# A two-pass quantised matmul kernel: condition weights loaded on half the partitions, and other pairs computed with W as the weights

## Chip, cores and metric

The kernel runs on one core of one Trainium2 chip. The metric is the device time of one execution in microseconds (us), the median of several runs. Before the change it is 345.73 us (three runs, 345.34 to 346.18).

## What is computed

The input x has 128 batches of 64 channels by 1024 positions. Each batch has a condition (0 to 15) that picks a 64x64 matrix. The result of that first product is quantised with one scale for the whole tensor, multiplied by a quantised 1024x1024 weight, scaled back, and added to x with a bias.

```python
W = weights[condition]                       # 128 matrices of 64x64
y = jnp.einsum('bct,bcd->bdt', x, W)
input_scale = jnp.maximum(jnp.max(jnp.abs(y)) / 448.0, 1e-12)
y_q = jnp.round(jnp.clip(y / input_scale, -448.0, 448.0))
weight_q = ...                               # the same for the 1024x1024 weight
out = jnp.einsum('bsi,oi->bso', y_q, weight_q) * (input_scale * weight_scale) + bias
return x + out
```

The scale needs the largest |y| of all batches, so no second product can start before the last y is known. That makes two passes.

## The kernel before

**Pairs.** Two batches (2 x 64 channels = 128 rows) make a pair; there are 64 pairs, 0 to 63. A pair's x is a 128x1024 tile of 512 KB.

**First pass, y.** For each pair TensorE computes y into PSUM, ScalarE copies it to a slot in SBUF (line 564), and VectorE takes its largest absolute value (line 623). Pairs 53, 54 and 63 stay in PSUM and are not copied; pair 62 is reduced straight from PSUM. There are two ways to compute y:

- *x as the weights* (line 475): eight 128x128 blocks of x are loaded as weights, one after the other, and the pair's two 64x64 matrices, laid as a block diagonal in `w_sel`, are streamed through. The result has positions on the partitions, as the second product wants it. In the profile each of these fp32 products counts as two, so a pair is 16 matmuls of line 475.
- *W as the weights* (line 467, the pairs in the list `flipped`): the 64x64 matrices are the weights and x is streamed, in four products on quarters of the array (8 in the profile). The result has channels on the partitions, so it must be transposed in the second pass by a DMA. Such a pair's x comes from `x_half`, the same bytes in another order.

GpSimd fills `w_sel` (four pairs at a time) and `w_pair` (five pairs) from `w_all`, the table of all 16 matrices (line 387). `w_all` must be there on all 128 partitions: channels of a pair's first batch read partitions 0 to 63, those of its second batch partitions 64 to 127.

**Order in the first pass.** SyncE issues all x loads from one queue: first `cond_w` (the table, line 299), x of pairs 0 to 7, and then x of pair p + 8 when y of pair p is done (line 303). Between them stand eight loads of the 1024x1024 weight and twelve spills of y to DRAM; the loads of x and all of these share the DMA engines. TensorE may start pair p only when the ScalarE copy of pair p - 2 has left its PSUM buffer, when x of p has landed, and when its matrices are selected (`y_of`, line 455). GpSimd also rounds the big weight beside pairs 36 to 51, and VectorE clips it at lines 641 to 646.

**Between the passes.** VectorE reduces the last pairs, TensorE spreads the maximum to all partitions, VectorE makes the scale, and the rounding of the first y starts the second pass.

**Second pass.** For step n = 0 to 63, in the order of the list `order`: ScalarE rounds y (line 570), VectorE clips it (line 666), TensorE does 16 matmuls of 128x512 (line 500), and VectorE adds bias and x (lines 676 and 683). SyncE loads x again and stores the result, after a planner's list (`second_pass_slots`) of which slot comes free when. A flipped pair is rounded eight steps ahead (line 591), transposed by a DMA that ScalarE issues six steps ahead (line 596), and used from its slot. The flipped pairs stand at fixed steps of the order, every fifth.

**Before any of it** TensorE runs 10 unused products (line 483) while the first data arrive.

Of the kernel before, what the change touches and what calls it, by code (L numbers as in the profile page):

```python
# [12 lines left out]
P = 128  # L13
# [5 lines left out]
SLOTS = 49  # L19
# [4 lines left out]
def adaln_ffn_kernel(nc: bass.Bass, x, x_half, cond, cond_w, ffn_wt, ffn_b, out):  # L24
# [5 lines left out]
    B, C, T = x.shape  # L30
    D = C
    NCOND = cond_w.shape[1] // D
    _, O = ffn_wt.shape
    PAIRS = B * C // P
# [12 lines left out]
    LAST = PAIRS - RING  # L47
    PLACED = LAST - 3
    IN_PSUM = (PLACED, PLACED + 1, PAIRS - 1)
    LATE_SPILLS = (50, 51)  # L50
    spilled = [13, 17, 21, 22, 26, 29, 30, 33, 35, 38, 39, 42, *LATE_SPILLS]
    flipped = [PLACED - 5, PLACED - 1] + list(range(LAST - 1, PAIRS - 2))
    copied = [p for p in range(PAIRS) if p not in IN_PSUM]
    kept = [p for p in copied if p not in spilled and p not in flipped]
    N_SPILL = len(spilled)
# [59 lines left out]

    order = [IN_PSUM[0], IN_PSUM[1], kept[0], IN_PSUM[2]] + kept[1:] + spilled
    for k, p in enumerate(flipped):
        order.insert(22 + 5 * k, p)
    flip_steps = [order.index(p) for p in flipped]


# [59 lines left out]
    with ExitStack() as ctx:  # L181
# [3 lines left out]
        def sem(name):  # L185
            return ctx.enter_context(nc.semaphore(name))

        slots = sb("slots", [P, SLOTS + 1, T], F32)
        w_qt = sb("w_qt", [P, TC, O], F16)
        w_sel = sb("w_sel", [P, SELS, P], F32)  # L190
        x_q = sb("x_q", [P, 2, T], I16)
        cond_in = sb("cond_in", [1, B], I32)
# [9 lines left out]
        w_all = slots[:, SLOTS, :].rearrange("p (k d) -> p k d", k=NCOND)  # L202
# [40 lines left out]
        s_cond = sem("cond_ready")  # L243
        s_wcond = sem("cond_w_loaded")
# [6 lines left out]
        s_zero = sem("consts_zeroed")  # L251
        s_ones = sem("ones_ready")
        s_const = sem("consts_ready")
        s_sel = sem("w_sel_ready")
        s_bias = sem("bias_loaded")
        s_chain = sem("dve_chain")
        s_part = sem("max_of_each_partition")
# [25 lines left out]
        def _(sp):  # L283
# [12 lines left out]
                j = spilled.index(p)  # L296
                sp.dma_start(y_dram[j * P:(j + 1) * P, :], slots[:, y_slot(p), :]).then_inc(s_spill[j % TRANSIT], 16)

            sp.dma_start(slots[:, SLOTS, :], cond_w).then_inc(s_wcond, 16)  # L299
            for p in range(RING):  # L300
                load_x(p)
            for p in range(LAST - 1):
# [58 lines left out]
        @block.gpsimd  # L361
        def _(pool):
            pool.memset(w_sel[:, :, :], 0.0).then_inc(s_zero, 1)
            pool.memset(ident, 0.0).then_inc(s_zero, 1)
            pool.wait_ge(s_zero, 2)
            pool.affine_select(out=ident, in_=ident, compare_op=ALU.not_equal, fill=1.0, base=0,
                               pattern=[[-1, P]], channel_multiplier=1).then_inc(s_const, 1)

            def place_w(p, h):

                cols = slice(h * D, (h + 1) * D)
                if p in flipped:
                    return slice(0, P), w_pair[:, flipped.index(p) % FLIP_W, cols]
                rows = slice(h * C, (h + 1) * C)
                return rows, w_sel[rows, p % SELS, cols]

            def indices(pairs):
                _, idx = nc.values_load_multi_w_load_instructions(
                    cond_in[0:1, bass.ds(pairs * 4, 4)], engines=[mybir.EngineType.Pool], min_val=0, max_val=NCOND - 1,
                    skip_runtime_bounds_check_because="cond_in is clamped to the table's range")  # L380
                return idx

            def take(p, idx):

                for h in range(2):
                    rows, place = place_w(p, h)
                    last = pool.tensor_copy(place, w_all[rows, bass.ds(idx[2 * (p % 2) + h], 1), :]  # L387
                                            .rearrange("p a d -> p (a d)"))
                last.then_inc(s_sel, 1)

            def select(group, first=False, chunks=()):


                for q in range(SELS):
                    if q % 2 == 0:
                        idx = indices(group * (SELS // 2) + q // 2)
                    if first and q == 0:
                        pool.wait_ge(s_wcond, 16)
                    pool.wait_ge(s_y, group * SELS + (RING - SELS + q + 1))
                    p = group * SELS + q  # L400
                    if chunks and (p in flipped or p - 1 in flipped):
                        pool.wait_ge(s_sel, p)
                    take(p if chunks else q, idx)
                    if chunks and q % 2 == 1:
                        pool.wait_ge(s_sel, group * SELS + q + 1)
                        if chunks[0] == 0 and q == 1:
                            pool.wait_ge(s_scal, 1)
                        round_w(chunks[q // 2])
                        pool.wait_ge(s_wint, 1 + chunks[q // 2] + 1)

            def round_w(c):
                pool.wait_ge(s_wint, 1 + c)
                pool.tensor_scalar(w_int(c), w_raw(c), scal[:, 0:1], 0.0, ALU.mult, ALU.add).then_inc(s_wint, 1)  # L413

            pool.wait_ge(s_const, 1)
            pool.wait_ge(s_cond, 17)
            select(0, first=True)
            with pool.Fori(1, W_GROUP) as group:
                select(group)
            pool.sem_inc(s_wint, 1)  # L420
            for k in range(TC // 2):
                select(W_GROUP + k, chunks=(2 * k, 2 * k + 1))
            for p in selected[LAST_SEL:]:
                idx = indices(p // 2)
                done = selected.index(p)
                if (p in flipped) != (selected[done - 1] in flipped):
                    pool.wait_ge(s_sel, done)
                if p in flipped:
                    k = flipped.index(p)
                    if k >= FLIP_W:  # L430
                        pool.wait_ge(s_y, RING + flipped[k - FLIP_W] + 1)
                else:
                    user = max(n for n in range(p) if n % SELS == p % SELS and n not in flipped)
                    pool.wait_ge(s_y, RING + user + 1)
                take(p, idx)

        @block.tensor
        def _(pe):
# [15 lines left out]

            def y_of(p):
                pe.wait_ge(s_sel, selected.index(p) + 1)
                if p in copied or p == PAIRS - 1:
                    pe.wait_ge(s_ycopy, copies(p - 1) + 1)
                elif p == IN_PSUM[0]:
                    pe.wait_ge(s_scal, 1)  # L460
# [18 lines left out]
                last.then_inc(s_y, 1)  # L479

            pe.wait_ge(s_ones, 1)
            for _ in range(10):
                pe.matmul(unread[0][:, 0:P], ones, ones, start=True, stop=True)  # L483
            pe.wait_ge(s_const, 1)
            for p in range(PAIRS - 1):
# [113 lines left out]
        def _(dve):  # L599
# [19 lines left out]
            dve.wait_ge(s_cond, 16)  # L619
            dve.tensor_scalar(cond_in[:, :], cond_raw, 0.0, float(NCOND - 1), ALU.max, ALU.min).then_inc(s_cond, 1)  # L620

            def reduce_y(p, y):
                dve.tensor_reduce(y_max[:, p:p + 1], y, axis=AX_X, op=ALU.max, apply_absolute_value=True  # L623
                                  ).then_inc(s_yred, 1)
# [23 lines left out]
            p = IN_PSUM[-1]  # L648
# [89 lines left out]
```

## Time and profile before

| | us |
|---|---|
| median of the runs | 345.73 |
| the profiled execution | 345.4 |
| its span, first to last instruction | 343.6 |
| from the start of the span to the first y matmul | 5.99 |
| first y matmul to the first matmul of the second pass | 113.50 |
| second pass to its last full matmul of line 500 | 219.45 |

The profiled execution's own time is 1.8 us longer than its span, the part before and after the first and last instruction. Times inside the trace count from the start of the span. TensorE is busy 337.5 us of the span, VectorE 267.6, ScalarE 136.0, GpSimd 40.4.

### The profile page before, as it was taken

The page shows a single profiled execution, that of the slowest core. Times are in us where ns is not written, and L with a number is a line of the kernel's source. Part 1 is how long each engine was busy: PE and PEld are TensorE (multiplying, and loading weights), DVE is VectorE, ACT ScalarE, POOL GpSimd, SP SyncE. Part 2 cuts the span into 40 slices and gives each one's busy share as a digit, 9 for nine tenths or more (in the row PEclk, how much of TensorE's full clock was granted, in tenths as well). Part 3 has the DMA queues.
Part 4 walks back from the last instruction along what each step waited for, and adds up shares of the span by engine and source line. Part 5 has one row for each costly group of instructions (what it writes and reads, how often), then busy time and mean ns, then how long its engine had stood idle before and what let it go on. Part 6 is the DMA issues. An engine that isn't in the chain of part 4 may idle for free.

```text
span 343.6 us, 5380 instructions
## 1 busy us (share of the span) xinstructions
PE 337.5 (98%) x2017; PEld 207.7 (60%) x2017; DVE 267.6 (78%) x288; ACT 136.0 (40%) x129; POOL 40.4 (12%) x144
## 2 busy tenths in 40 slices
PE   8999999999999999999999999999999999999996
PEld 8999999999883544444444444444444444444443
DVE  0667999877789728997979969696969696968686
ACT  1555555555656443334343415151515151514110
POOL 3222222265652000000000000000000000000000
PEclk9999999999999999999999999999999999999999
DMA  7999999999999728899999999999999999999644
GB/s 257 414 408 411 412 411 417 415 416 419 415 417 401 281 84 278 291 407 418 418 407 416 332 403 407 415 278 401 282 375 382 409 400 407 331 365 359 224 183 183
DMA packets 43226, 123.29 MB, mean 359 GB/s; under 512 B 13249, under 2 KB 13506, under 8 KB 43202
## 3 DMA queue, kind: packets, MB, share of 16 engines
q1 hardware_dynamic: 33696, 120.60, 91.1%
q10 hardware_dynamic: 9506, 2.36, 4.2%
q8 instruction: 16, 0.26, 0.3%
q14 instruction: 8, 0.07, 0.1%
HBM read 79.69 MB, written 40.89 MB: 351 GB/s over the span
## 4 chain that ended last, share of the span: by engine, by line
PE 93%; DVE 3%; DMA 1%; ACT 1%; issue 0%; SPq 0%; ACTq 0%; DVEq 0%
PE ps L500 64%; PE ps L475 28%; DVE y_max L623 3%; DMA slots<-in_x 1%; PE ps L467 1%; ACT slots L564 1%; PE ps L538 1%; PE ps L452 0%; PE ps L446 0%; ACT slots L561 0%; DVE slots L683 0%; SPq L299 0%; ACT x_q L577 0%; DVE all_max L611 0%; DVE x_q L691 0%
## 5 line engine op out<-in xcount | busy, mean ns | idle before, releaser
L500 PE MATMUL ps<-w_qt,x_q 128*128 128x512 f16 x584 | 129.7, 380 | 0.3 <-DVE x_q L691 0.3
L475 PEld LDWEIGHTS ps<-w_sel,slots 128*128 128x128 f32 x880 | 99.3, 193 | 3.3 <-issue 2.1
L475 PE MATMUL ps<-w_sel,slots 128*128 128x128 f32 x880 | 100.2, 277 | 0.5 <-DMA slots<-in_x 0.2
L500 PEld LDWEIGHTS ps<-w_qt,x_q 128*128 128x128 f16 x584 | 57.0, 98 | 69.5 <-PE ps L452 0.7
L683 DVE SCALAR_TENSOR_TENSOR slots<-ps,scal,slots 128x1024 f32<-128x1024 f32 (+1 forms) x66 | 82.4, 1249 | 13.1 <-PE ps L500 10.2
L623 DVE TENSOR_REDUCE y_max<-slots 128x1 f32<-128x1024 f32 x60 | 72.3, 1219 | 25.4 <-ACT slots L564 25.1
L564 ACT ACTIVATE slots<-ps 128x1024 f32<-128x1024 f32 x60 | 61.1, 1024 | 49.7 <-PE ps L475 45.0
L676 DVE TENSOR_TENSOR slots<-slots 128x1024 f32<-128x1024 f32 x64 | 77.7, 1215 | 0.0
L570 ACT ACTIVATE x_q<-slots,scal 128x1024 int16<-128x1024 f32 x34 | 39.1, 1149 | 89.4 <-PE ps L500 89.4
L500 PE MATMUL ps<-w_qt,w_sel 128*128 128x512 f16 x288 | 65.1, 380 | 0.0
L500 PEld LDWEIGHTS ps<-w_qt,w_sel 128*128 128x128 f16 x288 | 28.2, 98 | 34.0
L570 ACT ACTIVATE w_sel<-slots,scal 128x1024 int16<-128x1024 f32 x18 | 20.7, 1150 | 46.5 <-PE ps L500 46.5
L387 POOL COPY w_sel<-slots 64x64 f32 x110 | 26.0, 237 | 60.7 <-PE ps L475 52.0
L500 PE MATMUL ps<-w_qt,slots 128*128 128x512 f16 x144 | 32.6, 380 | 0.0
L666 DVE TENSOR_SCALAR x_q<-x_q 128x1024 f16<-128x1024 int16 x36 | 15.2, 423 | 20.9 <-ACT x_q L570 20.9
L500 PEld LDWEIGHTS ps<-w_qt,slots 128*128 128x128 f16 x144 | 14.1, 98 | 17.0
L666 DVE TENSOR_SCALAR w_sel<-w_sel 128x1024 f16<-128x1024 int16 x18 | 7.6, 424 | 9.2 <-ACT w_sel L570 9.2
L591 ACT ACTIVATE slots<-slots,scal 128x1024 int16<-128x1024 f32 x9 | 10.2, 1133 | 0.0
L467 PE MATMUL ps<-slots,x_q 64*64 64x512 f32 x72 | 9.2, 610 | 0.9 <-issue 0.9
L636 DVE TENSOR_REDUCE w_max<-slots 128x1 f32<-128x1024 f32 x8 | 9.7, 1210 | 0.0
L413 POOL TENSOR_SCALAR w_qt<-slots,scal 128x1024 int16<-128x1024 f32 x8 | 9.2, 1152 | 1.1 <-POOL w_sel L387 0.4
L483 PE MATMUL ps<-x_q 128*128 128x128 f32 x20 | 4.6, 428 | 1.1 <-DVE x_q L616 1.1
(35 smaller groups left out, 41.0 us busy)
## 6 DMA issues: line engine op xcount, KB each, us to landing
slots<-in_x SPq DMA_DIRECT2D x117, 512.0 KB, 10.0
out<-slots SPq DMA_DIRECT2D x63, 512.0 KB, 9.2
y_dram<-slots SPq DMA_DIRECT2D x14, 512.0 KB, 11.4
slots<-y_dram SPq DMA_DIRECT2D x14, 512.0 KB, 12.6
slots<-in_x_half SPq DMA_DIRECT2D x9, 512.0 KB, 9.0
slots<-in_ffn_wt SPq DMA_DIRECT2D x8, 512.0 KB, 9.2
slots<-in_x SPq DMA_DIRECT2D x4, 256.0 KB, 4.6
slots<-in_cond_w SPq DMA_DIRECT2D x1, 512.0 KB, 3.4
```

Source lines behind the costliest of these rows:

```text
L387: last = pool.tensor_copy(place, w_all[rows, bass.ds(idx[2 * (p % 2) + h], 1), :] .rearrange("p a d -> p (a d)"))
L467: last = pe.matmul(y_at(p)[cols, g * BANK:(g + 1) * BANK], w_pair[rows, flipped.index(p) % FLIP_W, cols], slots[rows, x_slot(p), h * BANK: ...
L475: last = pe.matmul(y_at(p)[:, c * P:(c + 1) * P], slots[:, x_slot(p), c * P:(c + 1) * P], w_sel[:, p % SELS, :], start=True, stop=True)
L500: return pe.matmul(product_at(n)[:, half_out], weights[:, c * P:(c + 1) * P].bitcast(F16), w_qt[:, c, half_out], start=(c == 0), stop=(c = ...
L564: act.activation(slots[:, slot, :], y_at(p), ACT.Copy).then_inc(s_ycopy, 1)
L570: act.activation(x_q_of(n), y, ACT.Copy, scale=scal[:, 1:2]).then_inc(s_round, 1)
L591: act.activation(flip_place, slots[:, y_slot2(flip_steps[k]), :], ACT.Copy, scale=scal[:, 1:2]).then_inc(s_flround, 1)
L623: dve.tensor_reduce(y_max[:, p:p + 1], y, axis=AX_X, op=ALU.max, apply_absolute_value=True).then_inc(s_yred, 1)
L636: link(dve.tensor_reduce(w_max[:, c:c + 1], w_raw(c), axis=AX_X, op=ALU.max, apply_absolute_value=True))
L666: dve.tensor_scalar(x_q_of(n).bitcast(F16), x_q_of(n), -Q_MAX, Q_MAX, ALU.max, ALU.min).then_inc(s_xq, 1)
L676: dve.tensor_tensor(xn, xn, bias, ALU.add).then_inc(s_biased, 1)
L683: dve.scalar_tensor_tensor(xn, product, scal[:, 2:3], xn, ALU.mult, ALU.add).then_inc(s_fin, 1)
```

## The change

Two things are changed.

1. `cond_w` is loaded once, on partitions 0 to 63 (256 KB in place of 512). VectorE makes the other half: it selects the second batch's matrix of pair 0 directly from partitions 0 to 63, and then copies the table to partitions 64 to 127. TensorE waits for that first selection (`s_selfirst`), and GpSimd waits for the copy before it selects pair 1. One of the 10 unused products at the start is left out.
2. The flipped pairs are 50, 51, 52 and 55 to 61, ten in place of nine (48, 52, 55 to 61). The two late spills are pairs 48 and 49 in place of 50 and 51. The flipped pairs stand at steps 17, 22, ... 62 of the second pass; before, at 22, 27, ... 62.

```diff
--- before.py
+++ after.py
@@ -47,9 +47,9 @@
     LAST = PAIRS - RING
     PLACED = LAST - 3
     IN_PSUM = (PLACED, PLACED + 1, PAIRS - 1)
-    LATE_SPILLS = (50, 51)
+    LATE_SPILLS = (48, 49)
     spilled = [13, 17, 21, 22, 26, 29, 30, 33, 35, 38, 39, 42, *LATE_SPILLS]
-    flipped = [PLACED - 5, PLACED - 1] + list(range(LAST - 1, PAIRS - 2))
+    flipped = list(range(PLACED - 3, PLACED)) + list(range(LAST - 1, PAIRS - 2))
     copied = [p for p in range(PAIRS) if p not in IN_PSUM]
     kept = [p for p in copied if p not in spilled and p not in flipped]
     N_SPILL = len(spilled)
@@ -115,7 +115,7 @@
     order = [IN_PSUM[0], IN_PSUM[1], kept[0], IN_PSUM[2]] + kept[1:] + spilled
     for k, p in enumerate(flipped):
-        order.insert(22 + 5 * k, p)
+        order.insert(17 + 5 * k, p)
     flip_steps = [order.index(p) for p in flipped]
@@ -252,6 +252,7 @@
         s_ones = sem("ones_ready")
         s_const = sem("consts_ready")
         s_sel = sem("w_sel_ready")
+        s_selfirst = sem("first_pairs_second_block_ready")
         s_bias = sem("bias_loaded")
         s_chain = sem("dve_chain")
         s_part = sem("max_of_each_partition")
@@ -296,7 +297,7 @@
                 j = spilled.index(p)
                 sp.dma_start(y_dram[j * P:(j + 1) * P, :], slots[:, y_slot(p), :]).then_inc(s_spill[j % TRANSIT], 16)
-            sp.dma_start(slots[:, SLOTS, :], cond_w).then_inc(s_wcond, 16)
+            sp.dma_start(slots[0:C, SLOTS, :], cond_w).then_inc(s_wcond, 16)
             for p in range(RING):
                 load_x(p)
             for p in range(LAST - 1):
@@ -380,9 +381,9 @@
                     skip_runtime_bounds_check_because="cond_in is clamped to the table's range")
                 return idx
-            def take(p, idx):
-                for h in range(2):
+            def take(p, idx, batches=range(2)):
+                for h in batches:
                     rows, place = place_w(p, h)
                     last = pool.tensor_copy(place, w_all[rows, bass.ds(idx[2 * (p % 2) + h], 1), :]
                                             .rearrange("p a d -> p (a d)"))
@@ -394,13 +395,13 @@
                 for q in range(SELS):
                     if q % 2 == 0:
                         idx = indices(group * (SELS // 2) + q // 2)
-                    if first and q == 0:
-                        pool.wait_ge(s_wcond, 16)
+                    if first and q < 2:
+                        pool.wait_ge(s_wcond, 16 + q)
                     pool.wait_ge(s_y, group * SELS + (RING - SELS + q + 1))
                     p = group * SELS + q
-                    if chunks and (p in flipped or p - 1 in flipped):
+                    if chunks and (p in flipped) != (p - 1 in flipped):
                         pool.wait_ge(s_sel, p)
-                    take(p if chunks else q, idx)
+                    take(p if chunks else q, idx, range(1 if first and q == 0 else 2))
                     if chunks and q % 2 == 1:
                         pool.wait_ge(s_sel, group * SELS + q + 1)
                         if chunks[0] == 0 and q == 1:
@@ -454,6 +455,8 @@
             def y_of(p):
                 pe.wait_ge(s_sel, selected.index(p) + 1)
+                if p == 0:
+                    pe.wait_ge(s_selfirst, 1)
                 if p in copied or p == PAIRS - 1:
                     pe.wait_ge(s_ycopy, copies(p - 1) + 1)
                 elif p == IN_PSUM[0]:
@@ -479,7 +482,7 @@
                 last.then_inc(s_y, 1)
             pe.wait_ge(s_ones, 1)
-            for _ in range(10):
+            for _ in range(9):
                 pe.matmul(unread[0][:, 0:P], ones, ones, start=True, stop=True)
             pe.wait_ge(s_const, 1)
             for p in range(PAIRS - 1):
@@ -619,6 +622,17 @@
             dve.wait_ge(s_cond, 16)
             dve.tensor_scalar(cond_in[:, :], cond_raw, 0.0, float(NCOND - 1), ALU.max, ALU.min).then_inc(s_cond, 1)
+            dve.wait_ge(s_cond, 17)
+            _, idx = nc.values_load_multi_w_load_instructions(
+                cond_in[0:1, 0:2], engines=[mybir.EngineType.DVE], min_val=0, max_val=NCOND - 1,
+                skip_runtime_bounds_check_because="cond_in is clamped to the table's range")
+            dve.wait_ge(s_zero, 2)
+            dve.wait_ge(s_wcond, 16)
+            dve.tensor_copy(w_sel[C:P, 0, D:P], w_all[0:C, bass.ds(idx[1], 1), :].rearrange("p a d -> p (a d)")
+                            ).then_inc(s_selfirst, 1)
+            dve.tensor_copy(slots[C:P, SLOTS, :], slots[0:C, SLOTS, :]).then_inc(s_wcond, 1)
             def reduce_y(p, y):
                 dve.tensor_reduce(y_max[:, p:p + 1], y, axis=AX_X, op=ALU.max, apply_absolute_value=True
                                   ).then_inc(s_yred, 1)
@@ -721,9 +735,9 @@
     from concourse.bass_utils import run_bass_kernel_spmd
     by_c = np.asarray(L0_cond_weights).transpose(1, 0, 2).reshape(L0_cond_weights.shape[1], -1)
-    pairs = np.asarray(x).reshape(-1, 2, x.shape[1], 2, x.shape[2] // 2)[[48, 52, 55, 56, 57, 58, 59, 60, 61]]
+    pairs = np.asarray(x).reshape(-1, 2, x.shape[1], 2, x.shape[2] // 2)[[50, 51, 52, 55, 56, 57, 58, 59, 60, 61]]
     x_half = pairs.transpose(0, 3, 2, 1, 4).reshape(len(pairs), 2 * x.shape[1], x.shape[2])
-    inputs = {"x": x, "x_half": x_half, "cond": itok_B_0_15, "cond_w": np.concatenate([by_c, by_c]),
+    inputs = {"x": x, "x_half": x_half, "cond": itok_B_0_15, "cond_w": by_c,
               "ffn_wt": np.asarray(L0_ffn_weight).T, "ffn_b": L0_ffn_bias}
     nc = bacc.Bacc("TRN2", target_bir_lowering=False, num_devices=1, dynamic_dma_scratch_size=512)
     arrays, args = {}, []
```

On TensorE, in the first pass after the weight's maximum is spread (line 446 before, 447 now), the runs of products stand as follows. A pair is 8 products `w_sel,slots` in this listing, or 4 products `slots,x_q` if it is flipped. Before:

```order
L446 MATMUL ps<-x_q,part_max 128x128
L475 MATMUL ps<-w_sel,slots 128x128 x120
L467 MATMUL ps<-slots,x_q 64x512 x4
L475 MATMUL ps<-w_sel,slots 128x128 x24
L467 MATMUL ps<-slots,x_q 64x512 x4
L475 MATMUL ps<-w_sel,slots 128x128 x16
L467 MATMUL ps<-slots,x_q 64x512 x28
```

and now:

```order
L447 MATMUL ps<-x_q,part_max 128x128
L478 MATMUL ps<-w_sel,slots 128x128 x136
L470 MATMUL ps<-slots,x_q 64x512 x12
L478 MATMUL ps<-w_sel,slots 128x128 x16
L470 MATMUL ps<-slots,x_q 64x512 x28
```

Pairs 33 to 49 are now one run of 17, pairs 50 to 52 are three flipped pairs in a row, and from pair 53 on nothing has moved.

On VectorE, at the start of the program, with what each waits for (`cond_w_loaded` is the table's load, `y_copied` a ScalarE copy). Before:

```order
L616 MEMSET x_q 128x128
L620 TENSOR_SCALAR cond_in<-x_q 1x128 [waits cond_ready]
L623 TENSOR_REDUCE y_max<-slots 128x1 [waits y_copied] x15
```

and now:

```order
L619 MEMSET x_q 128x128
L623 TENSOR_SCALAR cond_in<-x_q 1x128 [waits cond_ready]
L627 TENSOR_LOAD cond_in [waits cond_ready]
L632 ISA [waits cond_w_loaded,consts_zeroed]
L632 COPY w_sel<-slots 64x64
L634 COPY slots<-slots 64x1024
L637 TENSOR_REDUCE y_max<-slots 128x1 [waits y_copied] x15
```

A register load and two copies now stand ahead of VectorE's first reduction.

On ScalarE, around the first flipped pair of the second pass (570 or 573 rounds a y, 591 or 594 rounds a flipped one, 596 or 599 issues its transpose). Before:

```order
L570 ACTIVATE x_q<-slots,scal 128x1024 x2
L570 ACTIVATE w_sel<-slots,scal 128x1024
L591 ACTIVATE slots<-slots,scal 128x1024
L570 ACTIVATE x_q<-slots,scal 128x1024 x2
L596 DMA_TRANSPOSE slots<-slots 128x8x128
```

and now:

```order
L573 ACTIVATE x_q<-slots,scal 128x1024
L594 ACTIVATE slots<-slots,scal 128x1024
L573 ACTIVATE x_q<-slots,scal 128x1024
L573 ACTIVATE w_sel<-slots,scal 128x1024
L599 DMA_TRANSPOSE slots<-slots 128x8x128
```

The first such group now comes five steps earlier (for step 17), after 9 rounded steps in place of 14; the later ones stand where they stood.

## Rows read from the trace of the kernel before

**Rows 1.** The page: engines' busy time; GB/s in 40 slices of the span

```profile
PE 337.5 (98%) x2017; PEld 207.7 (60%) x2017; DVE 267.6 (78%) x288; ACT 136.0 (40%) x129; POOL 40.4 (12%) x144
...
GB/s 257 414 408 411 412 411 417 415 416 419 415 417 401 281 84 278 291 407 418 418 407 416 332 403 407 415 278 401 282 375 382 409 400 407 331 365 359 224 183 183
```

**Rows 2.** The chain that ended last, in order of time: start, us, what

```profile
1.23 4.62 DMA slots<-in_x
...
5.99 59.94 PE ps L475 x528
...
66.15 26.81 PE ps L475 x240
...
105.66 1.03 ACT slots L564
...
106.72 9.17 DVE y_max L623 x8
...
119.49 219.45 PE ps L500 x1016
```

**Rows 3.** TensorE in order of time, pairs 48 to 63: start, us

```profile
92.88 1.09 PE L467 MATMUL ps<-slots,x_q 64*64 64x512 f32 x8
94.19 5.60 PE L475 MATMUL ps<-w_sel,slots 128*128 128x128 f32 x48 [0.22 <-ACT slots L564]
99.72 1.09 PE L467 MATMUL ps<-slots,x_q 64*64 64x512 f32 x8
100.73 3.84 PE L475 MATMUL ps<-w_sel,slots 128*128 128x128 f32 x32
104.50 1.95 PE L467 MATMUL ps<-slots,x_q 64*64 64x512 f32 x16
106.78 2.00 PE L467 MATMUL ps<-slots,x_q 64*64 64x512 f32 x16 [0.33 <-issue]
109.05 2.01 PE L467 MATMUL ps<-slots,x_q 64*64 64x512 f32 x16 [0.26 <-issue]
...
112.34 3.84 PE L475 MATMUL ps<-w_sel,slots 128*128 128x128 f32 x32
```

**Rows 4.** Loads of x of pairs 53 and 62: issued, and us to landing

```profile
L292 SPq DMA_DIRECT2D slots<-in_x x1: 328/328/328, 89.4 to 89.4; - x1
...
DMA to landing us min/median/max: 10.7/10.7/10.7
...
L292 SPq DMA_DIRECT2D slots<-in_x x1: 328/328/328, 104.6 to 104.6; - x1
...
DMA to landing us min/median/max: 6.9/6.9/6.9
```

**Rows 5.** Windows: busy (count) of PE, PEld, DVE, ACT, POOL; PEclk, DMA share, GB/s

```profile
3.00:4.00 1.00, 1.00 (x6) 1.00 (x6) 0.00 (x0) 0.00 (x0) 0.00 (x0) 1.00 1.00 293
...
6.00:7.00 1.00, 1.00 (x5) 1.00 (x6) 0.00 (x0) 0.00 (x0) 0.49 (x3) 1.00 1.06 420
...
8.00:9.00 1.00, 1.00 (x12) 1.00 (x11) 0.00 (x0) 0.39 (x1) 0.23 (x1) 1.00 1.03 422
```

**Rows 6.** VectorE in order of time, the end of the first pass

```profile
103.59 2.34 DVE L623 TENSOR_REDUCE y_max<-ps 128x1 f32<-128x1024 f32 x2
106.72 8.03 DVE L623 TENSOR_REDUCE y_max<-slots 128x1 f32<-128x1024 f32 x7 [0.78 <-ACT slots L564]
```

**Rows 7.** All engines in order of time, the start

```profile
1.13 4.61 PE L483 MATMUL ps<-x_q 128*128 128x128 f32 x20 [1.13 <-DVE x_q L616]
...
4.40 2.19 POOL L387 COPY w_sel<-slots 64x64 f32 x8 [2.40 <-DMA slots<-in_cond_w]
```

**Rows 8.** VectorE and ScalarE in order of time, second pass, steps 6 and 16

```profile
146.86 1.28 DVE L683 SCALAR_TENSOR_TENSOR slots<-ps,scal,slots 128x1024 f32<-128x1024 f32 x1
...
168.04 1.47 ACTq L596 DMA_TRANSPOSE slots<-slots  x1
```

**Rows 9.** DMA issues of the whole span: count, us to landing

```profile
slots<-slots ACTq DMA_TRANSPOSE x9, 14.8
```

## The prediction, made before the changed kernel ran

> **What bounds the kernel now.** I read the page first. TensorE is busy 98% of the span [rows 1], so any time to be won must come out of its own chain or out of what it waits for. Then the chain that ended last [rows 2]. It has five stretches: a DMA of x that TensorE waits for (to 5.85, first y matmul at 5.99), TensorE alone on the y products, one ScalarE copy at 105.66 followed by eight VectorE reductions, a short chain for the scale, and from 119.49 on 1016 matmuls in 219.45 us, 0.216 us each without a gap. The second pass is TensorE's rate and nothing else; the change keeps its 64 steps. So what is to be won lies ahead of 119.49.
>
> In the first pass a pair of line 475 costs 26.81 / 15 = 1.787 us [rows 2]. A flipped pair costs 1.02 us of TensorE (99.72 to 100.73) [rows 3], but the pair behind it may have to wait for a ScalarE copy of 1.03 us [rows 2]: pair 49 starts 1.31 us after pair 48, not 1.02, with 0.22 us idle on that copy [rows 3]. A flipped run goes at 2.27 us for two pairs (106.78 to 109.05) [rows 3].
>
> Next I ask what stands close behind TensorE. The DMA engines move 401 to 419 GB/s in every slice from 8.6 to 112 us [rows 1]: they never catch up, a load of x is 10.7 us in the queue at pair 53, and 6.9 us even at pair 62 [rows 4]. In such a queue a load lands when all bytes ahead of it have been moved, however early it is issued. So landing times are a second clock of the first pass. x of pair 53 lands at 89.4 + 10.7 = 100.1 and is used at 100.73, 0.6 us later; x of pair 62 lands at 104.6 + 6.9 = 111.5 and is used at 112.34, 0.8 us later [rows 3, 4]. What TensorE needs between a landing and its first matmul is 0.14 us, from the start (5.85 to 5.99) [rows 2]. Those are 0.5 and 0.7 us of room. TensorE can gain no more than that unless the landings come earlier too.
>
> After pair 55 VectorE leads: it waits 0.78 us for the copy of pair 55, and from 106.72 it is never idle until the last maximum [rows 6]. A gain up to pair 55 passes on whole to the end of the pass, as long as VectorE keeps some of these 0.78 us idle.
>
> **The flipped pairs, step by step.** Pairs 48 and 49 become plain, 2 x 1.787 = 3.57 us. Each seam between the two kinds costs about 0.1 us (pairs 53 and 54, plain between flipped ones, take 3.77 us from 100.73 to 104.50, not 3.57) [rows 3]; the seam at pair 48 moves to pair 50. So pair 50 starts at 92.88 + 3.57 = 96.45. Pairs 50 and 51 take a flipped run's 2.27 us (a wait of about 0.2 on a copy is in it, as behind pair 48), and pair 52 takes 1.02. So TensorE could start pair 53 at 96.45 + 2.27 + 1.02 = 99.7 in place of 100.73: **1.0 us** of gain by TensorE's own rate. From pair 53 on the pattern is the same as before.
>
> VectorE behind it: the reductions come at 8.03 / 7 = 1.15 us each [rows 6]. The flipped pairs come faster than that, but pairs 48 and 49 and the two reductions from PSUM let it catch up. Before, it finished pairs 53 and 54 at 103.59 + 2.34 = 105.93 and was idle until 106.72. The number of reductions is the same, and the work that could pile up is three flipped pairs at 1.1 us against 1.15 us each, with the same two clips among them as before. I expect it free by about 105.1 to 105.5, while the copy of pair 55 would end at 105.7 with a gain of 1.0. It does not bind. ScalarE has copies of 1.03 us and idles between plain pairs. GpSimd's `w_pair` has five places: pairs 50, 51, 52, 55 and 56 fit, and 60 and 61 still wait for 55 and 56, as before. The late spills are issued at the same place, behind the last x load, and by then pairs 48 and 49 are long copied, as 50 and 51 were.
>
> **The start.** The load of the table is halved, 256 KB less ahead of all x loads. At the later rate of 415 GB/s that is 0.63 us [rows 1]; at the 293 GB/s of the third microsecond, where the engines are busy at share 1.00 and still move less, 0.9 us [rows 5]. The other bound is nothing: 64 partitions at half the rate. No row here shows a load to 64 partitions. I take **0.5 us** for the time by which every landing comes earlier, nearer to the bytes: the stretch in which the table is loaded is slow already at full width (293 against 415 GB/s), so the width is not all that limits it, and half as many packets should cost about half.
>
> The Trainium skill has a rule that speaks against this (SBUF — State Buffer, section "Door 1: The DMA port swizzle"): partitions 0 to 63 are reached through only 8 of the 16 SBUF ports, so a tile on them is loaded at about half the rate. By it the halved load takes as long as the whole one, and the 0.5 us would be 0. No run here shows it yet.
>
> The first y matmul then comes at 5.99 - 0.5 = 5.5. The nine unused products end at about 5.74 - 0.46 = 5.3 (4.61 / 10 each) [rows 7], so they don't hold it. Ahead of it VectorE selects one 64x64 block; GpSimd's eight such copies take 2.19 us, 0.27 each [rows 7]. The table is there by 4.40 at the latest, so this ends by 4.8 even at twice GpSimd's price. The copy of the table (64x1024) is not in the trace; between 0.3 us and the 1.22 us or so of a 128x1024 reduction. GpSimd's pair 1 waits behind it, at worst to 4.8 + 1.3 = 6.1, and its matrices are ready at 6.7, against pair 1's start near 8. It is hidden by pair 0 on TensorE, and would cost its 1.3 us without that cover.
>
> TensorE runs slower at the start: 5 matmuls between 6 and 7 us, 12 between 8 and 9, though the granted clock reads 1.00 in both rows [rows 5]. By its pace that is the lower of its two levels. If the pace rises at the same moment as before, 0.5 us more at half pace is worth 0.25 us. This doesn't enter the sum, as the next step shows.
>
> **The sum.** At pair 53 TensorE's own way gives 1.0 + 0.25 = 1.25 us of gain. The landing allows 100.1 - 0.5 + 0.14 = 99.74, a gain of 1.0 (100.73 - 99.74). The smaller counts: gain = 0.5 + g, where g is the shift of the landings. x of pair 62 lands at 111.0, wanted at 111.3: enough. So 0.5 + 0.5 = 1.0 us, against the profiled execution's own 345.4: 344.4. That execution is 0.3 below the median of 345.73, so the forecast in the median's terms is **344.7**.
>
> **The second pass** costs nothing in this sum. The tenth flipped pair stands at step 17. Its transpose is issued 5 steps x 3.456 us ahead of the old first one at 168.04, so at about 150.8, and lands 14.8 us later, 165.6 [rows 8, 9]; step 17 begins at 119.49 + 17 x 3.456 = 178.2 [rows 2]. There are 12 us of room. Its clip adds less than a full-tile fp32 instruction (1.28) to VectorE near step 6, where VectorE ends at 148.1 [rows 8] a result whose buffer TensorE needs for step 10, at 154.1. Room 6 us. The kernel's end is unchanged.
>
> **Rivals.**
> - *Half the partitions at half the rate.* g is 0 to 0.15, the start stays near 5.99, and only the room at pair 53 is won: 0.5 to 0.65 us, 345.2. For it: no row shows that fewer partitions are loaded faster. Against it: the table's stretch is not at the steady rate anyway. By the rule of the skill above it is this. Chance 0.27.
> - *TensorE's rate alone*, if the landings move by more than 0.75 us (0.9 by the 293 GB/s): 1.3 to 1.5 us, 344.3. Chance 0.08.
> - *Nothing*: x of pairs 50 to 53 late by the same time as TensorE gets faster, or VectorE without its idle 0.78 us, so that the queue gives back what was won; within 0.2 us of 345.7. Against it stand the rooms above. Chance 0.08.
> - *Slower, by the pace at the start.* One unused product is gone, and TensorE stands idle before pair 0 somewhat longer if x lands late (0.25 us now). If the higher pace comes later than at 7 us, each us of delay costs 0.5. Since TensorE's own way has 1.0 us to give at pair 53, the change breaks even at 2 us of delay, and is 0.7 us slower at 3.4; I price it at 0.7, 346.4. Against it: the nine products still cover 4.2 us of the 4.6. The Trainium skill says (TensorE: Matmul & The Clock Gate, Part 1) that what raises the clock is time of activity and no number of matmuls; by it the lost product matters only through the pause. Chance 0.12.
> - The forecast itself, gain 0.8 to 1.2: chance 0.45.
>
> **Numbers.** A measurement of this kernel tells about 0.2%, 0.69 us, from no change. Forecast and TensorE's rate lie beyond it (0.53), as does a small part of the first rival's upper end; the first rival and "nothing" lie within (0.35 less that part); slower 0.12. The range goes from 344.0 (TensorE's rate with the runs' spread of 0.4) to 346.0 (which leaves out most of the slower case).
>
> **What the changed profile would show.** If right: first y matmul near 5.5; TensorE waiting for DMA at pair 52 or 53, at about 99.7, with x landed 0.14 us before; the first reduction of the last run at 105.7; the second pass starting at 118.5 and still 219.45 us long. If the half-rate rival holds: first y at 5.9 to 6.0, pair 53 at 100.2. If the pace rival holds, the row of 8 to 9 us has fewer than 12 matmuls. If second-pass matmuls take more than 219.5 us, the tenth transposed pair is not free, and I am wrong there.

## The result, and the profile after

| | before | changed |
|---|---|---|
| median of 7 runs, us | 345.73 | 344.85 |
| range of the runs | 345.34 to 346.57 | 344.41 to 344.93 |
| the profiled execution | 345.4 | 344.41 |
| its span | 343.6 | 342.5 |

The ratio of the runs is 0.9968, 95% interval [0.9959, 0.9977]. The change makes the kernel 0.88 us faster by the medians; 344.7 was forecast.

The chain that ended last in the changed kernel (start, us, what) answers to [rows 2]:

```profile
7.42 43.13 PE ps L478 x384
50.57 12.80 DMA slots<-in_x
...
63.50 2.02 PE ps L478 x16
...
99.71 3.81 PE ps L478 x32
...
105.67 9.17 DVE y_max L637 x8
...
118.44 219.45 PE ps L503 x1016
```

Two things are new. A DMA of x stands in the middle of the first pass: x of pair 32, issued at 50.57, lands at 63.37, and pair 32 starts 0.13 us behind it; TensorE idles there for 0.46 us. And pair 53 starts at 99.71 in place of 100.73. From there on the chain is the old one, 1.02 to 1.05 us earlier: the last run of reductions starts at 105.67 (before 106.72), the second pass at 118.44 (before 119.49), and it is again 219.45 us long for 1016 matmuls. Ahead of pair 53 the profile names GpSimd's selections as the end of the waits; the views below say that it was the load.

Pair 32 had no room before the change either. In the trace of before its x was issued at 51.5 and took 12.3 us, so it landed at 63.8, and the pair started at 63.90:

```profile
L292 SPq DMA_DIRECT2D slots<-in_x x1: 327/327/327, 51.5 to 51.5; - x1
...
DMA to landing us min/median/max: 12.3/12.3/12.3
```

```profile
63.90 1.35 PE L475 MATMUL ps<-w_sel,slots 128*128 128x128 f32 x10
```

TensorE in order of time, from pair 48 on, as in [rows 3]:

```profile
91.83 4.29 PE L478 MATMUL ps<-w_sel,slots 128*128 128x128 f32 x37
96.05 1.09 PE L470 MATMUL ps<-slots,x_q 64*64 64x512 f32 x8
97.34 2.18 PE L470 MATMUL ps<-slots,x_q 64*64 64x512 f32 x16 [0.20 <-POOL w_sel L388]
99.71 3.81 PE L478 MATMUL ps<-w_sel,slots 128*128 128x128 f32 x32 [0.19 <-POOL x_q L388]
```

the load of x of pair 53, as in [rows 4]:

```profile
L293 SPq DMA_DIRECT2D slots<-in_x x1: 328/328/328, 89.0 to 89.0; - x1
...
DMA to landing us min/median/max: 10.6/10.6/10.6
```

and GpSimd's selection of the matrices of pairs 53 and 54:

```profile
96.36 1.34 POOL L388 COPY w_sel<-slots 64x64 f32 x4 [0.95 <-PE ps L478]
```

Pair 50 starts at 96.05 and is followed by pair 51 at 97.34, 1.29 us later. x of pair 53 is issued at 89.0 and lands 10.6 us later, at 99.6; the pair starts 0.1 us behind it. GpSimd selects the pairs in order and had the matrices of pairs 53 and 54 ready by 97.70, 2.0 us ahead; the selection that the profile names (`x_q`) is one of a later flipped pair. So the load holds pair 53, not GpSimd. Before, the same load landed at 100.1 and had 0.6 us to spare.

VectorE, as in [rows 6]:

```profile
105.67 3.49 DVE L637 TENSOR_REDUCE y_max<-slots 128x1 f32<-128x1024 f32 x3 [0.86 <-ACT slots L567]
```

It still idles 0.86 us before the copy of pair 55 comes (0.78 before), so it never became the bound. The start, all engines in order of time:

```profile
0.79 0.56 SPq L300 DMA_DIRECT2D slots<-in_cond_w  x1
...
1.41 1.04 SPq L289 DMA_DIRECT2D slots<-in_x  x2
...
4.69 0.24 DVE L632 COPY w_sel<-slots 64x64 f32 x1 [2.34 <-DMA slots<-in_cond_w]
4.85 0.68 DVE L634 COPY slots<-slots 64x1024 f32<-64x1024 f32 x1
...
5.17 2.02 PE L478 MATMUL ps<-w_sel,slots 128*128 128x128 f32 x16
```

The first y matmul comes at 5.17, where 5.5 was forecast. The table's copy takes 0.68 us and lies beside pair 0, as expected. The surprise is in the first rows: to issue the halved load takes SyncE 0.56 us, and x of pair 0 is issued at 1.41. Before, these rows read

```profile
0.79 0.38 SPq L299 DMA_DIRECT2D slots<-in_cond_w  x1
1.23 0.89 SPq L288 DMA_DIRECT2D slots<-in_x  x2
```

### The profile page after: what moved, and what is told of

Same layout as the page of the kernel before. It is cut to its first block, busy times and chain, and to the rows that moved or that the text cites. A ratio compares the mean times of both kernels' runs of the same rounds, so it can differ in the third digit from the quotient of the medians.

```text
span 342.5 us, 5365 instructions
## 1 busy us (share of the span) xinstructions
PE 335.7 (98%) x2007; PEld 205.1 (60%) x2007; DVE 268.3 (78%) x290; ACT 135.9 (40%) x129; POOL 39.7 (12%) x143
## 4 chain that ended last, share of the span: by engine, by line
PE 88%; DMA 5%; DVE 3%; POOLq 1%; issue 1%; ACT 1%; POOL 1%; DVEq 0%
PE ps L503 64%; PE ps L478 23%; DMA slots<-in_x 4%; DVE y_max L637 3%; DMA slots<-in_cond_w 1%; PE ps L541 1%; POOL w_sel L388 0%; POOLq L379 0%; PE ps L470 0%; ACT slots L567 0%; PE ps L453 0%; POOLq L388 0%; PE ps L447 0%; DVE slots L634 0%; ACT slots L564 0%
## 5 line engine op out<-in xcount | busy, mean ns | idle before, releaser
L503 PE MATMUL ps<-w_qt,x_q 128*128 128x512 f16 x576 | 127.7, 379 | 0.3 <-DVE x_q L705 0.3
L478 PE MATMUL ps<-w_sel,slots 128*128 128x128 f32 x864 | 97.9, 275 | 1.0 <-DMA slots<-in_x 0.5
L478 PEld LDWEIGHTS ps<-w_sel,slots 128*128 128x128 f32 x864 | 96.9, 192 | 3.2 <-issue 2.1
L573 ACT ACTIVATE x_q<-slots,scal 128x1024 int16<-128x1024 f32 x33 | 37.9, 1149 | 89.6 <-PE ps L503 89.6
L503 PE MATMUL ps<-w_qt,w_sel 128*128 128x512 f16 x280 | 63.4, 379 | 0.0
L503 PE MATMUL ps<-w_qt,slots 128*128 128x512 f16 x160 | 36.2, 379 | 0.0
L503 PEld LDWEIGHTS ps<-w_qt,slots 128*128 128x128 f16 x160 | 15.6, 98 | 18.9
L470 PE MATMUL ps<-slots,x_q 64*64 64x512 f32 x80 | 10.3, 609 | 1.1 <-ACT slots L567 0.5
L594 ACT ACTIVATE slots<-slots,scal 128x1024 int16<-128x1024 f32 x10 | 11.3, 1132 | 0.0
L470 PEld LDWEIGHTS ps<-slots,x_q 64*64 64x64 f32 x80 | 2.4, 131 | 7.5 <-issue 3.5
```

The lines of the kernel that those rows point to most:

```text
L470: last = pe.matmul(y_at(p)[cols, g * BANK:(g + 1) * BANK], w_pair[rows, flipped.index(p) % FLIP_W, cols], slots[rows, x_slot(p), h * BANK: ...
L478: last = pe.matmul(y_at(p)[:, c * P:(c + 1) * P], slots[:, x_slot(p), c * P:(c + 1) * P], w_sel[:, p % SELS, :], start=True, stop=True)
L503: return pe.matmul(product_at(n)[:, half_out], weights[:, c * P:(c + 1) * P].bitcast(F16), w_qt[:, c, half_out], start=(c == 0), stop=(c = ...
L573: act.activation(x_q_of(n), y, ACT.Copy, scale=scal[:, 1:2]).then_inc(s_round, 1)
L594: act.activation(flip_place, slots[:, y_slot2(flip_steps[k]), :], ACT.Copy, scale=scal[:, 1:2]).then_inc(s_flround, 1)
```

## The experiments

**Theory A**, from the prediction: the DMA queue is full from the start to the end of the first pass, so x lands by its own clock; TensorE gains its 1.0 us of rate only as far as the landings allow. **Theory B**: TensorE's own rate decides, and the queue has no say. Each run below was timed beside the kernel before. That took 345.78 us beside four of them (only the start, only the other pairs, less in the queue, x of pair 0 in one transfer), 345.84 beside the ten unused products, and 345.62 beside the four halved spills, the 256 KB at full width and the changed kernel's second timing.

**Only the start.** The changed kernel with the old pairs (one wait of GpSimd and the input `x_half` follow the list of pairs):

```diff
-    LATE_SPILLS = (48, 49)
+    LATE_SPILLS = (50, 51)
-    flipped = list(range(PLACED - 3, PLACED)) + list(range(LAST - 1, PAIRS - 2))
+    flipped = [PLACED - 5, PLACED - 1] + list(range(LAST - 1, PAIRS - 2))
-        order.insert(17 + 5 * k, p)
+        order.insert(22 + 5 * k, p)
```

> Only the start of the change (table on 64 partitions, nine unused products), with the old flipped pairs 48, 52, 55 to 61. Theory A (the landings of x set the pace): TensorE is about 1.0 us early at pair 1 as in the changed kernel (7.42 against 8.41), but is caught by x of pair 32, which lands only 0.4 us earlier than before; from there on no pair of the old pattern stands closer than that, so the gain is 0.4 us, 345.3. Theory B (TensorE's own rate, the queue has no say): the 1.0 us of the start is kept, 344.7.

Measured: 345.49 us, 0.29 less than before, ratio 0.999 [0.998, 0.9999]. Its profiled execution was the slowest of its runs (346.47), so its chain is used for its shape and not for its times:

```profile
8.52 43.13 PE ps L478 x384
...
51.66 12.70 DMA slots<-in_x
...
64.50 2.02 PE ps L478 x16
```

Here too x of pair 32 ends TensorE's wait, and no later load stands in the chain. The interval of the gain is 0.03 to 0.69 us: Theory A's 0.4 lies in it, the 1.0 us of Theory B does not. The 1.0 us of the start was in any case an accident of one execution: pair 1 starts at 8.52 here. The landings scatter too: x of pair 32 lands at 64.4 here and at 63.4 in the changed kernel, with the same bytes ahead of it.

**Only the other pairs.** The kernel before with the new pairs and late spills, the table whole (the diff above, read the other way, on the kernel before).

> Only the other flipped pairs and late spills, with the table loaded whole on 128 partitions and ten unused products. Theory A: x of pair 53 lands at 100.1 as before, so pair 53 starts at 100.25 in place of 100.73, a gain of 0.5 us, 345.2, and TensorE waits about 0.5 us for it. Theory B: the 1.0 us of TensorE's own rate, 344.7, with no such wait. A third way: the tenth transposed pair costs something in the second pass, then 1016 matmuls take more than 219.45 us.

Measured: 345.13 us, 0.65 less, ratio 0.9986 [0.9977, 0.9995]. TensorE in order of time and the load of x of pair 53:

```profile
96.85 1.09 PE L467 MATMUL ps<-slots,x_q 64*64 64x512 f32 x8
...
100.56 3.81 PE L475 MATMUL ps<-w_sel,slots 128*128 128x128 f32 x32 [0.19 <-POOL x_q L387]
```

```profile
L292 SPq DMA_DIRECT2D slots<-in_x x1: 328/328/328, 89.8 to 89.8; - x1
...
DMA to landing us min/median/max: 10.6/10.6/10.6
```

x lands at 89.8 + 10.6 = 100.4, and pair 53 starts at 100.56: the landing decides. The interval of the gain is 0.17 to 0.80 us: it holds Theory A's 0.5 and not Theory B's 1.0. The 1016 matmuls of the second pass take 219.45 us here too, so the third way is out. The two parts alone give 0.29 + 0.65 = 0.94 us, together 0.88: within these intervals they add, as Theory A says (room at pair 53 plus shift of the landings).

**Less in the queue.** The changed kernel with half a spill; the load back in the second pass moves the same half, and the other half of pair 13's y is left out:

```diff
+                cols = slice(0, BANK) if p == 13 else slice(0, T)
-                sp.dma_start(y_dram[j * P:(j + 1) * P, :], slots[:, y_slot(p), :]).then_inc(s_spill[j % TRANSIT], 16)
+                sp.dma_start(y_dram[j * P:(j + 1) * P, cols], slots[:, y_slot(p), cols]).then_inc(s_spill[j % TRANSIT], 16)
```

> The changed kernel, but the spill of pair 13 and its load back move only half of the columns (that half of pair 13's y is left out). 256 KB less stand in the queue ahead of x of pair 18 and all later ones. Theory A: landings from there on come 0.6 us earlier, the wait at pair 32 (0.6 us) nearly vanishes, pair 53 starts at about 99.1 in place of 99.71, and the kernel takes 344.2. Theory B: no landing matters, 344.85 as the changed kernel.

Measured: 344.29 us, ratio to before 0.9958 [0.9943, 0.9973]: 0.56 us below the changed kernel's 344.85 by the medians, and 0.58 below the run with x of pair 0 in one transfer (344.87), which was timed beside the same kernel before. Nothing of TensorE's, VectorE's or ScalarE's work has changed, so Theory B does not allow this. The chain of its profiled execution:

```profile
7.50 57.41 PE ps L480 x512
...
88.39 10.97 DMA slots<-in_x
...
99.49 3.81 PE ps L480 x32
...
118.22 219.45 PE ps L505 x1016
```

The wait at pair 32 is gone, as expected, and the second pass is no shorter, so the gain does not come from the smaller load back. Pair 53 still waits for its x. It starts at 99.49, only 0.22 us earlier than in the changed kernel's profile, where 99.1 was expected: one profile does not show the 0.56 us that the medians do.

**Where the queue ends as the limit.** The same for the first four spills and their loads back (`p in spilled[:4]`).

> As the run in which pair 13's spill moved half, but for the first four spills (pairs 13, 17, 21, 22); half of the y of these four pairs is left out. 1 MB less stands ahead of x of pair 32 and of pair 53, 2.5 us at 415 GB/s. Theory A says that the gain ends where TensorE's own rate begins: no wait for x at pairs 32, 52 and 53 any more, pair 53 about 15.1 + 2.2 us behind pair 43 by its own pace, and 0.8 to 1.1 us gained over the changed kernel in place of 2.5, 343.8 to 344.05. If the queue were not the limit, 344.85; if it alone were, 342.4.

Measured: 343.88 us, ratio 0.9946 [0.9933, 0.996]; 0.71 below the changed kernel run beside it (344.59). The two do not overlap: 343.25 to 344.11 against 344.36 to 345.10. The load of x of pair 53, and TensorE in order of time:

```profile
L293 SPq DMA_DIRECT2D slots<-in_x x1: 328/328/328, 88.2 to 88.2; - x1
...
DMA to landing us min/median/max: 9.0/9.0/9.0
```

```profile
95.21 1.09 PE L472 MATMUL ps<-slots,x_q 64*64 64x512 f32 x8
...
98.59 3.84 PE L480 MATMUL ps<-w_sel,slots 128*128 128x128 f32 x32
```

x lands at 88.2 + 9.0 = 97.2, 2.4 us earlier than in the changed kernel, nearly the 2.5 us that 1 MB less was expected to give; the kernel gains 0.7 of them. Pair 53 starts 1.4 us after the landing, without idle time: from pair 50 to pair 53 it takes 98.59 - 95.21 = 3.38 us, against 3.66 in the changed kernel (96.05 to 99.71) and 3.29 in the prediction's sum. This is TensorE's own rate. The chain has 33 plain pairs in 59.40 us from 5.28 on and no DMA in it.

**Ten unused products again.** `range(9)` back to `range(10)` in the changed kernel.

> The changed kernel with ten unused products again. They end near 5.4 and hold the first y matmul by about 0.2 us. Theory A: the wait at pair 32 absorbs it, 344.85. Theory B: 0.1 to 0.2 us slower, 345.0. Theory of the pace at the start: if the lost product delayed the higher pace, this kernel would show it earlier; in the changed kernel's trace pair 0 already ran at the higher pace.

Measured: 344.79 us, ratio 0.9971 [0.9958, 0.9984]. That is 0.06 below the changed kernel's 344.85, within the spread of the runs. In the profiled execution the first y matmul comes at 5.53, and x of pair 32 ends a wait of TensorE again: a delay at the start is absorbed.

**x of pair 0 in one transfer.** In the changed kernel:

```diff
+                if p == 0:
+                    sp.dma_start(slots[:, 0, :], x_rows[0:P, :]).then_inc(s_xhalf[0][0], 16)
+                    return
```

> The changed kernel, but x of pair 0 is loaded by one transfer with rows of 4 KB in place of two with rows of 2 KB. TensorE starts later, since all of x must be there: about 5.4 to 5.8 in place of 5.17. Theory A: this start costs nothing, because the 0.6 us wait at pair 32 absorbs it; and if the 2 KB rows are why the stretch from 4 to 7 us moves only 338 to 381 GB/s, all landings come up to 0.25 us earlier, 344.6; if they are not, 344.85. Theory B: the later start is paid whole, 345.2 to 345.4.

Measured: 344.87 us, ratio 0.9973 [0.9963, 0.9982]. The later start (5.75 in the profile) costs nothing. There is no sign of the 0.25 us that the 2 KB rows might have cost, but so little is within the spread of the runs.

**The loads by themselves.** Four stages of 16 loads on an idle core.

> Nothing of the kernel's computation: only loads on an otherwise idle core, 16 in each of four stages one after the other: 128 partitions with rows of 4 KB, partitions 0 to 63 with rows of 4 KB, partitions 64 to 127 with rows of 4 KB, 128 partitions with rows of 2 KB; then eight stores of one loaded tile. If a half-width load runs at half the rate, stages 2 and 3 (4 MB each) take as long as stage 1 (8 MB), about 20 us, at some 200 GB/s. If it costs by its bytes, they take 10 us at about 400 GB/s. If 2 KB rows are slow in themselves, stage 4 is below stage 1's rate.

One execution was timed. Windows inside the four stages (GpSimd, clock, DMA share, GB/s):

```profile
10.00:24.00 14.00, 0.00 (x0) 1.00 1.03 408
30.00:48.00 18.00, 0.00 (x0) 1.00 1.04 212
53.00:70.00 17.00, 0.00 (x0) 1.00 1.04 209
78.00:84.00 6.00, 0.00 (x0) 1.00 0.97 360
```

SyncE's issues at the start of the second and of the fourth stage:

```profile
27.97 1.82 SPq L60 DMA_DIRECT2D tiles<-in_x  x3
```

```profile
72.61 1.76 SPq L60 DMA_DIRECT2D tiles<-in_x  x4
```

A stream of loads to 64 partitions moves 209 to 212 GB/s, half of the 408 of full-width ones, on either half of the partitions, with the engines busy all the time. A half-width load takes 1.82 / 3 = 0.61 us to issue, a full-width one 0.44. Full width with 2 KB rows moves 360 GB/s, less than the 408 of 4 KB rows.

**The 256 KB at full width.** If the half-width load gives back part of its bytes, the same bytes on 128 partitions should do better. In the changed kernel:

```diff
-            sp.dma_start(slots[0:C, SLOTS, :], cond_w).then_inc(s_wcond, 16)
+            sp.dma_start(slots[:, SLOTS, 0:BANK], cond_w).then_inc(s_wcond, 16)
...
+            act.activation(slots[C:P, SLOTS, BANK:], slots[C:P, SLOTS, 0:BANK], ACT.Copy).then_inc(s_fold, 1)
...
+            dve.tensor_copy(slots[0:C, SLOTS, BANK:], slots[C:P, SLOTS, 0:BANK]).then_inc(s_wcond, 1)
...
-            dve.tensor_copy(slots[C:P, SLOTS, :], slots[0:C, SLOTS, :]).then_inc(s_wcond, 1)
+            dve.tensor_copy(slots[C:P, SLOTS, 0:BANK], slots[0:C, SLOTS, 0:BANK]).then_inc(s_wcond, 1)
```

> The changed kernel, but the 256 KB of the table are loaded as 128 partitions with rows of 2 KB (conditions 0 to 7 on partitions 0 to 63, 8 to 15 on 64 to 127), and two copies by VectorE and one by ScalarE lay it out on all partitions. Theory C (a load to 64 partitions takes as long as one to 128, so the change won by it only a part of the 0.63 us of its bytes): SyncE issues the table in 0.4 us in place of 0.56, and all landings of x come 0.2 to 0.4 us earlier than in the changed kernel, 344.5 to 344.65. Theory D (the half table already won its bytes): no landing moves, 344.85, or 0.1 to 0.3 slower if the three copies hold pair 0 or 1.

Beside it ran the changed kernel once more:

> The changed kernel itself, unedited, beside the two others of this call: 344.85 again, within 0.3. Its second profile shows how far the start differs from one execution to the next: if x of pair 1 lands within 0.1 us of 7.28 again, the start is steady; the other runs say it is not (7.36 to 8.38 with the same load of the table).

Measured: 344.67 us, ratio to before 0.9968 [0.9956, 0.998]; the changed kernel beside it 344.59, ratio 0.9973 [0.9962, 0.9984]. No gain by the medians; both theories' times lie within the spread. The chain of its start, and TensorE near pair 53:

```profile
0.79 0.38 SPq L301
...
2.17 5.85 DMA slots<-in_x
...
8.15 57.41 PE ps L479 x512
```

```profile
96.08 1.09 PE L471 MATMUL ps<-slots,x_q 64*64 64x512 f32 x8
...
99.46 3.84 PE L479 MATMUL ps<-w_sel,slots 128*128 128x128 f32 x32
```

The issue is short again (0.38), and TensorE runs 57.41 us from pair 1 through 32 without a DMA in the chain. At pair 53 it does not wait either (3.38 us from pair 50, as in the run with four halves). In this execution x of pair 1 landed late, at 8.01, and from there TensorE's own rate led to 99.46. x of pair 53 landed at 99.0 (issued at 89.0, 10.0 us to landing). So in this execution the landings are off the path, and TensorE's start is the limit. Whether the landings of many executions come earlier by 0.2 to 0.4 is not shown: the profile agrees with it, one of this version against two of the changed kernel.

The changed kernel's second profile answers the question of the start. The chain:

```profile
5.32 59.93 PE ps L478 x528
...
88.73 10.72 DMA slots<-in_x
...
99.58 3.81 PE ps L478 x32
```

x of pair 1 landed at 7.3 again, but TensorE began more slowly (13 matmuls from 5 to 7 us in place of 19), and pair 1 started at 7.8 in place of 7.42. This time TensorE is not held at pair 32. Pair 53 waits again: its x lands at 88.73 + 10.72 = 99.45, and it starts at 99.58. So the wait at pair 53 is in both profiles of the changed kernel, the one at pair 32 in one of them.

No version tried does all the work and beats the changed kernel.

## Why the prediction was right, and where it was not

- **The mechanism.** It held, but for the place of the smallest room (below). Pair 53 waits for x (landed 99.6, forecast 99.6; started 99.71, forecast 99.74), the gain passes whole through VectorE, and the second pass keeps its 219.45 us. TensorE's own rate would have given more and did not: a lighter queue gave 0.56 us on top, then stopped at 0.7, though x then landed 2.4 us earlier.
- **The room at pair 53, 0.5 us.** Measured by the run with the new pairs alone: 0.65, with an interval of 0.17 to 0.80 that holds the 0.5. The chip's start differs from one execution to the next: pair 1 starts at 7.42 us in one execution of the changed kernel, and between 7.3 and 8.9 in the others here.
- **g, the shift of the landings, 0.5 us.** This is the weakest term. The medians make it smaller: 0.29 by the run with the start alone, and 345.13 - 344.85 = 0.28 by the changed kernel against the run with the pairs alone. But the interval of the first is 0.03 to 0.69, so that 0.5 was too large is likely and not shown. Single profiles can't settle it: x of pair 53 landed at 100.1 and 100.4 in two executions with the whole table, and at 99.6, 99.45 and (with ten unused products) 100.3 in three with the halved one.
- **The reason for g.** This is the step that was wrong. I had argued that the table's stretch is limited by other things than its width, and that half as many packets should cost about half (the row it used is that of 3 to 4 us, the fourth microsecond and not the third). The loads by themselves show that the width does count: 209 to 212 GB/s on 64 partitions, 408 on 128. The trace agrees with the rule that stood against me (the Trainium skill, SBUF — State Buffer, section "Door 1: The DMA port swizzle"): 64 partitions get about half the rate. SyncE also issues such a load 0.18 us more slowly and sends x of pair 0 off that much later, and the halved table itself landed no earlier: 3.68 us after its issue, where the whole one took 3.4. The rule's rival (g of 0 to 0.15) is not shown either; the medians lie above it. What the halved load wins in the kernel is seen in windows (clock, DMA share and GB/s last), before

```profile
2.00:3.00 1.00, 1.00 (x7) 1.00 (x7) 0.21 (x1) 0.70 (x1) 0.00 (x0) 1.00 0.94 336
...
4.00:5.00 1.00, 1.00 (x7) 1.00 (x6) 0.00 (x0) 0.00 (x0) 0.50 (x3) 1.00 0.91 195
5.00:6.00 1.00, 0.75 (x5) 0.49 (x4) 0.00 (x0) 0.00 (x0) 0.86 (x4) 1.00 0.88 268
```

(with 293 GB/s from 3 to 4 us, [rows 5]), and in the changed kernel:

```profile
2.00:3.00 1.00, 1.00 (x7) 1.00 (x7) 0.21 (x1) 0.70 (x1) 0.00 (x0) 1.00 0.59 156
3.00:4.00 1.00, 1.00 (x6) 1.00 (x6) 0.00 (x0) 0.00 (x0) 0.00 (x0) 1.00 1.04 264
4.00:5.00 1.00, 1.00 (x7) 0.85 (x5) 0.31 (x2) 0.00 (x0) 0.23 (x1) 1.00 1.02 338
5.00:6.00 1.00, 0.88 (x8) 0.86 (x8) 0.53 (x1) 0.00 (x0) 0.25 (x2) 1.00 0.96 356
```

In the two microseconds to 4.00 the changed kernel moves 420 KB in place of 629, 209 KB less, nearly the 256 KB that were saved. Up to there almost nothing is won. The lead comes from 4 to 6 us, where it moves 694 KB in place of 463: with the whole table the queue is slow there (443 KB in the run with the pairs alone), with the halved one it moved between 500 and 704 KB in seven executions. Why the whole table leaves the queue slow behind it, and why the halved one does so only at times, is open.
- **The two errors.** 0.5 + 0.5 were forecast, 0.65 + 0.28 measured. If the medians are taken as they stand, the errors cancel, and the forecast of 344.7 owes its closeness partly to that. Neither error is clear of the runs' spread.
- **The start is not a gain of its own.** Right in the result: a later start (one transfer for x of pair 0, or ten unused products) changes nothing that the runs can tell. But the prediction put the smallest room at pair 53, with 0.5 us, and missed pair 32, where the trace of before had none: x landed at 63.8, and the pair started at 63.90. There TensorE can come earlier only by what the landing does (63.37, 0.4 us earlier in the profiles). The sum was spared, since behind pair 32 TensorE still gained its 1.0 us of rate and reached pair 53 ahead of the landing: at the 3.38 us that pairs 50 to 52 take without a wait for x, it would have started at 96.05 + 3.38 = 99.43, 0.3 us before it did.
- **VectorE not bound, second pass free.** Right: 0.86 us idle where 0.78 were, ten transposed pairs without a gap in 1016 matmuls.
- **The slower rival, the pace at the start.** It did not come. Pair 0's 16 matmuls took 2.02 us in the changed kernel, hardly more than a pair at the higher pace (1.79), where the kernel before did 5 matmuls in the microsecond from 6 to 7 [rows 5]. The moment at which the pace rises differs between executions, and there is no sign that a tenth product brings it earlier: with ten of them the changed kernel did 7 matmuls from 6 to 7 us, with nine it did 11 in one execution and 8 in another.

## What to carry to other kernels

When the DMA queue is never empty, read the landing times as a second clock beside the engine that is busy 98%. The room between landing and use, at its smallest place, is what a faster engine can win; bytes taken out of the queue widen it, and both limits must be priced, since the smaller one is the gain. A load's shape counts as well as its bytes: in a stream, half the partitions moved half the bytes a second (209 to 212 against 408 GB/s). And where one profile has a start that scatters by a microsecond, take a term of 0.3 us from medians of runs that change that term alone, and from many of them: 12 runs left it between 0.03 and 0.69 here.

## What the runs showed of the hardware

- Loads to 64 partitions: 209 to 212 GB/s in a stream, on the lower or the upper half alike; 128 partitions: 408. SyncE needs 0.61 us to issue one of 64 rows, 0.44 for one of 128.
- The first microseconds of a program scatter: pair 1's first matmul came at 7.42 and 7.8 us in two executions of the changed kernel, and between 7.3 and 8.9 in all ten executions that were profiled. TensorE's later rate was the same to 0.01 us a pair (43.13 / 24 and 57.41 / 32 us).
- With fewer bytes ahead in the queue x lands earlier: x of pair 53 at 97.2 in place of 99.6 with 1 MB less ahead of it. With 256 KB less it landed only 0.2 us earlier in the one profile.
